# The integer alignment stage of a gated decoder in another order: three batches in flight, folded gate, copies on ACT, additions on POOL

## The diff under test

All of it is in `stage_align_int8`.

- The loop becomes `in_deep_phases`, which unrolls three steps ahead of its loop and six behind it; its steps have the parts ahead, front, middle and tail (the last is empty here). A first step for b = -2 does only the part ahead.
- In step b, DVE does normalize, `amax`, `scale`, `inv`, `shifted` and `clipped` for batch b + 1, `xa` and the statistics for b + 2, and `scaled` for b. `scale` and `scaled` get two buffers.
- PE does the alignment product for batch b + 3, then the transposes and the integer product for b + 1.
- The clip from both sides is done in the shifted form (`clipped`, float32), and the transposes are float32 ones. ACT takes the shift off again while it copies the transposed tile from PSUM to bfloat16, by a bias of -1.5 * 2^23.
- The gate is multiplied into the weights' scale and into the bias once, at the start of the stage. POOL adds the gated bias to `xa` (`xab`, for batch b + 2), and then `scaled` to that (`xo`, for b).
- SP loads batch b + 4 when `xa` of b + 2 is there.
- DVE, POOL and ACT wait at the start for the folded constants, ACT behind its loads of later weights.

```diff
@@ -1158,18 +1158,21 @@
 
         w8, w = sb("w8", [128, DT, D // 4], I32), sb("w", [128, DT, D], BF16)
         w_scale, bias = sb("w_scale", [128, D]), sb("bias", [128, D])
-        identb = sb("identb", [128, 128], BF16)
+        scaled_weight, gated_bias = sb("scaled_weight", [128, D]), sb("gated_bias", [128, D])
+        minus_round = sb("minus_round", [128, 1])
         ln = LayerNorm(k, ctx, "int8_ln")
         xa = sb("xa", [128, 2, D])
-        amax, scale, inv = sb("amax", [128, 1]), sb("scale", [128, 1]), sb("inv", [128, 1])
-        shifted, q = sb("shifted", [128, D]), sb("q", [128, D], BF16)
+        xab = sb("xab", [128, 2, D])
+        amax, scale, inv = sb("amax", [128, 1]), sb("scale", [128, 2]), sb("inv", [128, 1])
+        shifted, clipped = sb("shifted", [128, D]), sb("clipped", [128, D])
         qT = sb("qT", [128, DT, S], BF16)
-        scaled, biased = sb("scaled", [128, D]), sb("biased", [128, D])
-        e_ps, t_ps, a_ps = ps("e_ps", [128, 512]), ps("t_ps", [128, 1024], BF16), ps("a_ps", [128, 512])
+        scaled = sb("scaled", [128, 2, D])
+        e_ps, t_ps, a_ps = ps("e_ps", [128, 512]), ps("t_ps", [128, 512]), ps("a_ps", [128, 512])
         in_loaded = [sem(f"in_loaded{u}") for u in range(2)]
         x_stored = [sem(f"x_stored{u}") for u in range(2)]
-        weights_in, weights_cast, expanded, xa_ready, step_done, qT_ps, qT_ready, acc_done, out_step, xo_ready = map(sem, (
-            "weights_in", "weights_cast", "expanded", "xa_ready", "step_done", "qT_ps", "qT_ready", "acc_done", "out_step", "xo_ready"))
+        weights_in, weights_cast, expanded, xa_ready, step_done, qT_ps, qT_ready, acc_done, scaled_ready, xo_ready = map(sem, (
+            "weights_in", "weights_cast", "expanded", "xa_ready", "step_done", "qT_ps", "qT_ready", "acc_done", "scaled_ready", "xo_ready"))
+        xab_ready, setup = sem("xab_ready"), sem("setup")
         with nc.Block() as block:
 
             @block.sync
@@ -1179,11 +1182,11 @@
                     sp.dma_start(c[v][:, :], k.ins["ctx_1024"][n]).then_inc(in_loaded[v], 16)
                     sp.dma_start(p[v][:, :], path[:, bass.ds(n, 1), :].rearrange("i a j -> i (a j)")).then_inc(in_loaded[v], 16)
 
-                def step(b, u, front=True, main=True):
-                    if main:
-                        if not isinstance(b, int) or b + 2 < B:
-                            sp.wait_ge(xa_ready, after(b + 1))
-                            load(b + 2, u)
+                def step(b, u, ahead=True, front=True, middle=True, tail=True):
+                    if ahead and (not isinstance(b, int) or b + 4 < B):
+                        sp.wait_ge(xa_ready, after(b + 3))
+                        load(b + 4, u)
+                    if middle:
                         sp.wait_ge(xo_ready, after(b + 1))
                         sp.dma_start(x_out[b], xo[u][:, :]).then_inc(x_stored[u], 16)
 
@@ -1192,91 +1195,119 @@
                 sp.dma_start(w_scale[:, :], k.ins["L1_ffn_weight_scale"].rearrange("(a n) -> a n", a=1).to_broadcast([128, D])).then_inc(weights_in, 16)
                 sp.dma_start(bias[:, :], k.ins["L1_ffn_bias"].rearrange("(a n) -> a n", a=1).to_broadcast([128, D])).then_inc(weights_in, 16)
                 load(1, 1)
-                in_two_phases(sp, step)
+                step(-2, 0, front=False, middle=False, tail=False)
+                in_deep_phases(sp, step)
                 for u in range(2):
                     sp.wait_ge(x_stored[u], after(16 * B // 2))
 
             @block.gpsimd
             def _(pool):
                 k.prime(pool)
-                pool.tensor_copy(identb[:, :], k.ident[:, :]).then_inc(weights_cast, 1)
+                pool.memset(minus_round[:, :], -ROUND).then_inc(setup, 1)
                 pool.wait_ge(weights_in, after(48))
                 pool.tensor_copy(w[:, :, :], w8[:, :, :].bitcast(I8)).then_inc(weights_cast, 1)
-                with pool.Fori(0, B) as b:
-                    ln.inverse_root(pool, b)
+
+                def step(b, u, ahead=True, front=True, middle=True, tail=True):
+                    if ahead:
+                        ln.inverse_root(pool, b + 2)
+                    if middle:
+                        pool.wait_ge(xab_ready, after(b + 1))
+                        pool.wait_ge(scaled_ready, after(b + 1))
+                        pool.wait_ge(x_stored[u], stores(b, u))
+                        pool.tensor_tensor(xo[u][:, :], scaled[:, u, :], xab[:, u, :], ALU.add).then_inc(xo_ready, 1)
+                    if ahead:
+                        pool.wait_ge(xa_ready, after(b + 3))
+                        pool.wait_ge(xo_ready, after(b + 1))
+                        pool.tensor_tensor(xab[:, u, :], xa[:, u, :], gated_bias[:, :], ALU.add).then_inc(xab_ready, 1)
+
+                pool.wait_ge(setup, after(3))
+                step(-2, 0, front=False, middle=False, tail=False)
+                in_deep_phases(pool, step)
 
             @block.scalar
             def _(act):
                 for w_later in later_weights:
                     w_later.load(act)
+                act.wait_ge(setup, after(3))
+
+                def step(b, u, ahead=True, front=True, middle=True, tail=True):
+                    if front:
+                        act.wait_ge(qT_ps, after(b + 2))
+                        act.wait_ge(acc_done, after(b + 1))
+                        act.activation(qT[:, :, :], t_ps[:, 0:D].rearrange("p (t s) -> p t s", s=S), ACT.Identity,
+                                       bias=minus_round[:, :]).then_inc(qT_ready, 1)
+
+                in_deep_phases(act, step)
 
             @block.vector
             def _(dve):
-                def step(b, u, front=True, main=True):
+                def step(b, u, ahead=True, front=True, middle=True, tail=True):
                     nu = 1 - u
                     n = b + 1
                     if front:
-                        dve.wait_ge(in_loaded[nu], loads(n, nu, 3))
-                        dve.wait_ge(expanded, after(n + 1))
-                        dve.wait_ge(xo_ready, after(n - 1))
-                        dve.scalar_tensor_tensor(xa[:, nu, :], e_ps[:, 0:D], k.gates[:, 1:2], x[nu][:, :],
+                        ln.normalize(dve, n, xa[:, nu, :])
+                    if ahead:
+                        dve.wait_ge(in_loaded[u], loads(b + 2, u, 3))
+                        dve.wait_ge(expanded, after(b + 3))
+                        dve.wait_ge(xab_ready, after(b + 1))
+                        dve.scalar_tensor_tensor(xa[:, u, :], e_ps[:, 0:D], k.gates[:, 1:2], x[u][:, :],
                                                  ALU.mult, ALU.add).then_inc(xa_ready, 1)
-                        dve.wait_ge(xa_ready, after(n + 1))
-                        ln.statistics(dve, n, xa[:, nu, :])
-                    if main:
-                        dve.wait_ge(qT_ps, after(b + 1))
-                        dve.wait_ge(acc_done, after(b))
-                        dve.tensor_scalar(qT[:, :, :], t_ps[:, 0:D].rearrange("p (t s) -> p t s", s=S), QMIN, None, ALU.max).then_inc(qT_ready, 1)
-                        dve.wait_ge(acc_done, after(b + 1))
-                        dve.scalar_tensor_tensor(scaled[:, :], a_ps[:, 0:D], scale[:, :], w_scale[:, :], ALU.mult, ALU.mult).then_inc(out_step, 1)
-                        dve.wait_ge(out_step, after(b * 2 + 1))
-                        dve.tensor_tensor(biased[:, :], scaled[:, :], bias[:, :], ALU.add).then_inc(out_step, 1)
-                        dve.wait_ge(out_step, after(b * 2 + 2))
-                        dve.wait_ge(x_stored[u], stores(b, u))
-                        dve.scalar_tensor_tensor(xo[u][:, :], biased[:, :], k.gates[:, 5:6], xa[:, u, :], ALU.mult, ALU.add).then_inc(xo_ready, 1)
-                    if front:
-                        ln.normalize(dve, n, xa[:, nu, :])
+                    if front:
                         dve.wait_ge(ln.xn_ready, after(n + 1))
                         dve.tensor_reduce(amax[:, :], ln.xn[:, :], AX.X, ALU.max, apply_absolute_value=True).then_inc(step_done, 1)
+                    if ahead:
+                        dve.wait_ge(xa_ready, after(b + 3))
+                        ln.statistics(dve, b + 2, xa[:, u, :])
+                    if front:
                         dve.wait_ge(step_done, after(n * 5 + 1))
-                        dve.wait_ge(out_step, after(n * 2))
-                        dve.tensor_scalar(scale[:, :], amax[:, :], QEPS, 1.0 / QMAX, ALU.max, ALU.mult).then_inc(step_done, 1)
+                        dve.tensor_scalar(scale[:, nu:nu + 1], amax[:, :], QEPS, 1.0 / QMAX, ALU.max, ALU.mult).then_inc(step_done, 1)
+                    if middle:
+                        dve.wait_ge(acc_done, after(b + 1))
+                        dve.wait_ge(xo_ready, after(b - 1))
+                        dve.scalar_tensor_tensor(scaled[:, u, :], a_ps[:, 0:D], scale[:, u:u + 1], scaled_weight[:, :],
```

(49 more changed lines are left out.)

## The program it belongs to

```
x = x + tanh(g_xattn[1]) * align(ctx, layernorm(x))     # the path found by time warping, as a 0/1 matrix per batch
y = layernorm(x)
amax = max(|y|) over the features;  s = max(amax, 1e-6) / 127
q = clip(round(y / s), -128, 127)                       # whole numbers
x = x + tanh(g_ffn[1]) * ((q @ weight_q.T) * s * weight_scale + bias)
```

## Where the time went without the edit

| | us |
|---|---|
| runs shown | 1961.14, 1962.73, 1954.29 |
| their median | 1961.14 |
| the profiled execution | 1952.02 |
| its span, first to last instruction | 1950.2 |
| first alignment product of the stage | 1001.09 |
| last `scaled` of the stage | 1098.03 |
| first load of the next stage | 1102.10 |

### Profiler output for the unedited kernel

The page is one execution under the profiler, slowest core; times in us unless marked ns, Lnnn a source line. Parts: engine busy times, 40 slices in busy tenths (PEclk is TensorE's granted clock), DMA queues, the critical chain, the costliest instruction groups (busy, mean ns, idle before and its releaser), DMA issues. The chain is left out here.

```text
span 1950.2 us, 32155 instructions
## 1 busy us (share of the span) xinstructions
PE 1393.6 (71%) x9677; PEld 1166.9 (60%) x9677; DVE 1242.7 (64%) x3152; ACT 578.5 (30%) x1634; POOL 335.0 (17%) x474
## 2 busy tenths in 40 slices
PE   4759999999999864000013487877779899959998
PEld 2328888888888753000001266666668699848887
DVE  5876777677677656894757566766634466565554
ACT  2322212121222122000000055655535467632332
POOL 4650000000000011000001133333311011132221
PEclk9669999999999965555555589999889899979999
DMA  5541111121211144006062166666412111100000
GB/s 180 175 135 45 33 33 49 28 54 28 54 28 48 32 111 100 1 0 108 0 188 76 59 153 151 150 144 159 106 56 71 44 49 51 34 15 22 16 22 17
DMA packets 176324, 137.74 MB, mean 71 GB/s; under 512 B 16818, under 2 KB 170243, under 8 KB 173892
## 3 DMA queue, kind: packets, MB, share of 16 engines
q1 hardware_dynamic: 158864, 119.75, 23.7%
q10 hardware_dynamic: 17396, 17.23, 3.1%
HBM read 100.87 MB, written 36.06 MB: 70 GB/s over the span
## 5 line engine op out<-in xcount | busy, mean ns | idle before, releaser
L720 DVE TENSOR_TENSOR moa_oe<-moa_mask,moa_ogT 128x1024 fp32r<-128x1024 bf16 x128 | 155.4, 1225 | 35.9 <-PE moa_k_ps L93 32.8
L91 PE MATMUL moa_k_ps<-moa_w_out_hi,moa_oe 128*128 128x256 f32 x512 | 150.1, 293 | 13.6 <-DVE moa_oe L720 13.6
L1142 PE MATMUL warp_t_ps<-ident,warp_entry 128*128 128x128 f32 x1 | 0.5, 477 | 220.9 <-DVE warpb_hit L1125 220.9
L92 PE MATMUL moa_k_ps<-moa_w_out_lo,moa_oe 128*128 128x256 f32 x512 | 143.9, 281 | 0.0
L93 PE MATMUL moa_k_ps<-moa_w_out_hi,moa_oe 128*128 128x256 f32 x512 | 143.6, 280 | 0.0
L1142 PEld LDWEIGHTS warp_t_ps<-ident,warp_entry 128*128 128x128 f32 x1 | 0.2, 183 | 221.2 <-DVE warpb_hit L1125 221.2
L1857 PE MATMUL L_b_ps<-L_v,L_pT 128*128 128x128 f32 x1024 | 129.4, 285 | 1.4 <-DVE L_xo L1544 0.8
L1857 PEld LDWEIGHTS L_b_ps<-L_v,L_pT 128*128 128x128 f32 x1024 | 123.9, 200 | 6.8 <-issue 6.8
L1485 POOL TENSOR_TENSOR L_att<-L_masked,L_mask_add 128x512 f32<-128x512 f32 x64 | 81.4, 1271 | 179.1 <-DVE L_masked L1566 179.1
L91 PEld LDWEIGHTS moa_k_ps<-moa_w_out_hi,moa_oe 128*128 128x128 f32 x512 | 96.9, 189 | 22.4 <-issue 16.8
L1687 ACT ACTIVATE L_xnT<-L_b_ps 128x256 f32<-128x256 f32 x16 | 5.8, 365 | 351.1 <-PE L_b_ps L1779 351.1
(11 more groups left out here) (334 smaller groups left out, 3778.5 us busy)
## 6 DMA issues: line engine op xcount, KB each, us to landing
bounce<-L_rel SPq DMA_DIRECT2D x64, 258.0 KB, 4.2
moa_mask<-chosen SPq DMA_DIRECT2D x32, 512.0 KB, 5.9
L_shifted<-bounce SPq DMA_DIRECT2D x64, 256.0 KB, 4.3
ret_staged_values<-in_w_value_dram ACTq DMA_DIRECT2D x8, 512.0 KB, 3.8
ret_staged_outputs<-in_w_out_dram ACTq DMA_DIRECT2D x8, 512.0 KB, 3.9
ret_cT<-in_ctxT_pairs_dram SPq DMA_DIRECT2D x16, 256.0 KB, 2.8
L_x<-x_after SPq DMA_DIRECT2D x32, 128.0 KB, 2.1
L_cT<-in_ctxT_pairs_dram SPq DMA_DIRECT2D x32, 128.0 KB, 2.9
```

Of the source, the lines that this page charges most:

```text
L91: pe.matmul(out, x_hi, w_hi, start=first, stop=False)
L92: pe.matmul(out, x_hi, w_lo, start=False, stop=False)
L720: dve.tensor_tensor(oe[e % 2][:, :, :, :].rearrange("p a m s -> p a (m s)"), mask[:, e, :, :].rearrange("p m s -> p (m s)").unsqueeze(1).t ...
L1142: pe.transpose(t_ps[:, 0:128], entry[:, :], k.ident[:, :]).then_inc(entry_T, 1)
```

## Expected

DVE was taken as the only engine near its limit, 5.82 us per batch. A period of 3.6 + 0.4 = 4.0, start 7.1 later and end 0.2 shorter save 20.3 us: 1957.5 becomes 1937, range about 1925 to 1951.

## Timing with the edit

Run time went down by 0.92%.

| | before, us | after, us |
|---|---|---|
| median of 14 runs each | 1962.83 | 1943.99 |
| lowest and highest | 1954.29, 1966.28 | 1936.54, 1954.70 |
| the profiled execution, its span | 1952.02, 1950.2 | 1940.01, 1938.2 |
| alignment stage: first load issued to first load of the next stage | 106.0 | 85.7 |
| attention stage of layer 1, behind it, by the same measure | 318.9 | 325.0 |

The ratio is 0.9908, with an interval of 0.9892 to 0.9924: 18.1 us faster (14.9 to 21.2). The forecast was 1937 in a range of 1925 to 1951.

What follows compares the result with a forecast made beforehand.

Steps and rivals of the forecast that it cites:

- The stage, -20.3: Alignment stage, 16 batches: shorter by 20.3 us, from a period of 4.0 instead of 5.82, a later start and shorter end.
- The start: Stage start: ACT reaches its first `qT` only after its weight-load issues, so the first `scaled` comes 7.1 us later.
- DVE by itself, 3.6: DVE per batch: ten instructions of 3.35 us; 3.75 with gaps, 3.35 with overlaps as lower bound; 3.6 taken.
- The blocking, 0.4 by one addition: DVE beside POOL: `xo` holds up `clipped` in one partial block, adding 0.4 us per batch; bounds 0 and about 1.2.
- second rival: DVE beside POOL: both additions block, period 3.6 + 1.2 = 4.8, 8.3 us gained, 1949; chance 0.15.
- first rival: DVE beside POOL: no blocking, period 3.6, at best 3.35, 26.3 to 30.1 us gained, 1931 to 1927; chance 0.22.
- then normalize gets in ahead of `xab`: DVE beside POOL: after `xo` holds up `clipped`, normalize starts before POOL's second addition and should stay near 0.41 us.
- The trip "just covered", 1.95 against 2.07: From `clipped` through PE and ACT to `scaled`: 1.95 us, covered by 2.07 of DVE work, so the 0.78 wait goes.
- Loads at nothing: SP's loads of p: two periods of 4.0 us cover 5.5 plus three issues, so they cost nothing.
- the clock at 0.50: TensorE's granted clock: stays at its lower level; a rise, 1 to 2 us more gain, had chance 0.05.
- fourth rival: PE's wait for p ahead of the alignment product: loads land late, at 9 us period 6.05, 10 us slower, 1968; chance 0.03.
- The total, 1937: Whole kernel: the stage's 20.3 us taken off 1957.5, the mean of four times, giving 1937 us; chance 0.55.

Runs made afterwards that it cites:

- no_adds: Changed kernel with POOL's two additions cut to two columns of 256, all waits kept: stage 76.1 us, period 3.35.
- late_adds: Changed kernel with POOL's two additions held back until normalize is through: stage 77.8 us, period 3.38, ratio to before 0.9866.
- noclip: Changed kernel with POOL's additions held behind normalize, ACT's later weight loads moved to the warping stage, `clipped` left out: stage 67.6 us, 0.9802 of before.

## Afterwards

### Why the prediction was right, step by step

- **The stage, -20.3.** Measured -20.3, but out of three terms that were each off; that their sum is exact is luck. The period was to be 3.6 + 0.4 = 4.0, and is 3.89: 15 x 0.11 = 1.7 us better. The start was to lose 7.1, and lost 8.8: 1.7 worse. The end was to gain 0.2, and gained 0.1 (4.1 us from the last `scaled` to the next stage's load before, 4.0 after).
- **DVE by itself, 3.6.** This step failed, and so did its lower bound of 3.35. Take the two stretches, 0.41 + 0.54, off a middle period of after, 3.88, and 2.93 is left for DVE's own work; no_adds gives about the same, 3.35 less the wait of 0.41. That no_adds has a period of 3.35 as well is chance: there the trip sets it. The error lies in the gaps. Ten of 0.04 were charged, the old order's mean, and five overlaps taken off; in the timeline of after three of the ten joints have a gap of 0.03 to 0.04, and at the other seven the next instruction starts 0.03 to 0.08 early.
- **The blocking, 0.4 by one addition.** The form was right, and the place of the first block. The count and the size were wrong: both additions block, 0.95 us on DVE's path in after. So the period of 4.0 came near because 3.6 for 2.93 and 0.4 for 0.95 cancel to 0.11. Two blocks are the second rival's mechanism; its 4.8 failed since it put 1.2 onto 3.6, where 0.95 comes onto 2.93. (The first rival counts six of the ten instructions as out of reach of a block; in the earlier trace rows all but normalize, `shifted` and `clipped` are, seven.) The step "then normalize gets in ahead of `xab`" came true by the starts and did not help: normalize starts 0.07 before `xab` in 13 of the 15 batches of after in which they meet, and ends 0.15 after it in all 15. `clipped` starts 0.06 to 0.25 after `xo` and also ends 0.15 after it, in all 14 in which they meet. The Trainium skill ("SBUF — State Buffer", section "Who interferes with whom") says of DVE instructions in a mode with two ports that whichever of the two engines issues first gets the shared ports for its whole instruction and the other blocks fully. The trace agrees for `xo` and `clipped`; for normalize and `xab` the starts in the profile are the other way round, so these starts do not tell which of the two is held.
- **The trip "just covered", 1.95 against 2.07.** This failed too, without effect on the changed kernel. In the loop of late_adds the trip is 2.04 to 2.20, and the cover 1.68 to 1.91. The transposes take 0.69, not the 0.63 of the earlier trace rows; the copy with a bias and bfloat16 output 0.47, not the 0.38 of the plain one. Shorter hand-overs make up for that in the last batches alone, where the trip is 1.96. The cover was a sum of durations, although DVE's neighbours overlap by the 0.08 that another step of the prediction counted. So in the unblocked order the trip binds; in the changed kernel it is hidden by the very blocks, as `xab`'s holds normalize beside it.
- **The start.** That ACT's issues bind the first copy was right: it follows the last of them by 0.13, and what else the set-up needs was ready 3.7 us earlier. The size was off by 1.7, because the issues took 22.2 us where they had taken 20.6, and because of the longer copy.
- **Loads at nothing, and the clock at 0.50.** Both held in the middle of the stage: from 1025 to 1075 PE's idle time is put down to `clipped`, `qT` and `xa`, none to p. At the start PE waited 4.01 us for p, hidden behind the gate. The fourth rival's place is real: noclip meets it once everything else is quicker.
- **The total, 1937.** Of the 7 us to 1944, some 5 come from the base: 1957.5 was taken, the mean of four executions, and the median of 14 is 1962.83. The other 2 are the stage's 20.3 against a difference of medians of 18.8.

### What to carry to other kernels

When work goes to GpSimd, look at what VectorE issues in the moment when it is released: the same two additions cost 0.54 us a batch behind `scaled`, and 0.03 when they were let go four instructions later, behind normalize. An engine that gets its first compute in a stage should not have a queue of load issues ahead of it, nor the stage's own first loads share the transfers with weights for later; here moving those issues gained 8.9 us, about as much as all the blocking cost. And a stretched instruction is worth what its removal gives, not its extra length: ask whether it lies on the trip or beside it, and take a cover from start times, not from a sum of durations.

### What was not expected of the hardware

- The blocking showed at once in the set-up: the first folded constant took 0.79 us beside POOL's cast of the weights, the second, the same instruction without it, 0.34.
- POOL's inverse root, one column wide, takes 0.55 in before, and 0.69 in most batches of after; in late_adds both lengths come up, 0.55 to 0.71. Here DVE holds POOL back: in all 61 batches of these traces in which `shifted` starts 0.16 to 0.32 us after the root, the root ends 0.035 to 0.038 us after `shifted`, which keeps its 0.35. Where `shifted` starts 0.323 us or more after the root, the root keeps its 0.55. (It is longer, too, in 18 of the 20 batches in which `shifted` starts up to 0.15 us before it.) So the instruction that starts second by the profile can be the one that holds the other; why was not tried.
- The attention stage varied from 318.9 to 344.0 us on the same code, more than this change moved the whole kernel.
